# Graph attention with routed experts: another order of the work on VectorE, ScalarE and GpSimd in the attention steps, and another front

## The diff under test

Three of the four lists are put in another order, and `class` on VectorE is done one step later. For the last group but one, `classify` is called within `choose`. In the front, the second part of the row statistics and of the layer norm's scalars, and ScalarE's rounding of the layer 1 weights, change places, and the adjacency of units 2 and 3 is issued among the chunks of x.

```diff
-ACT_ORDER = (... ("norm2", 3), ("scores0", 0), ("ranks", 5), ("qkv1", 1), ("rows_h1", 2), ("probs0", 0))
+ACT_ORDER = (... ("norm2", 3), ("ranks", 5), ("scores0", 0), ("qkv1", 1), ("rows_h1", 2), ("probs0", 0))
 DVE_ORDER = (("qkv1", 2), ("rows_h1", 3), ("probs0", 1), ("scores1", 2), ("rows_x", 0), ("output", 3),
-             ("sums0", 1), ("qkv0", 0), ("probs1", 2), ("slots", 6), ("gate", 4), ("scores0", 0), ("rows_h0", 1), ("sums1", 2),
-             ("class", 4))
-POOL_ORDER = (("rows_x", -1), ("root2", 3), ("halves2", 3), ("book", 5), ("scatter", 6))
+             ("sums0", 1), ("qkv0", 0), ("slots", 6), ("class", 5), ("probs1", 2), ("rows_h0", 1), ("scores0", 0),
+             ("sums1", 2), ("gate", 4))
+POOL_ORDER = (("root2", 3), ("rows_x", -1), ("scatter", 6), ("halves2", 3), ("book", 5))
...
 # SyncE
                 for k in range(2, XCH):
+                    if k % 2 == 0 and k < 6:
+                        sp.wait_ge(mask_set, k // 2)
+                        adjacency(1 + k // 2)
                     x_chunk(k)
...
                 def next_adjacency(u, r):
-                    if u >= 2:
+                    if u >= 4:
...
-                next_adjacency(2, 2)
...
 # ScalarE, rows_hi
                         nc.scalar.activation(dst[:, 0, :], src, ACT.Copy).then_inc(hi[BANK[work]], 1)
-                        if u == 0:
-                            layer_1_weights()
-                            layer_norm_root(act, 1)
...
 # ScalarE, end of qkv_hi
+                    if (l, u) == (0, 0):
+                        layer_norm_root(act, 1)
+                        layer_1_weights()
...
 # VectorE, before the steps
                 dve.wait_ge(b_ready, 2)
+                row_statistics(per, LN_ENDS[1])
...
 # VectorE, rows_lo
-                        if u == 0:
-                            row_statistics(per, LN_ENDS[1])
-                            layer_norm_sums(dve, 1)
...
 # VectorE, end of qkv_lo
+                    if (l, u) == (0, 0):
+                        layer_norm_sums(dve, 1)
...
 # VectorE, end of choose
+                    if j == LAST_GROUP - 1:
+                        classify(u, r)
+
+                def next_classes(u, r):
+                    if u // 2 != LAST_GROUP - 1:
+                        classify(u, r)
...
-                    "class": classify,
+                    "class": next_classes,
```

More of the change, by code:

```diff
@@ L37 @@
 LAST = 6
-ACT_ORDER = (("rows_x", 0), ("scores1", 2), ("qkv0", 0), ("probs1", 2), ("rows_h0", 1), ("norm2", 3), ("scores0", 0),
-             ("ranks", 5), ("qkv1", 1), ("rows_h1", 2), ("probs0", 0))
+ACT_ORDER = (("rows_x", 0), ("scores1", 2), ("qkv0", 0), ("probs1", 2), ("rows_h0", 1), ("norm2", 3), ("ranks", 5),
+             ("scores0", 0), ("qkv1", 1), ("rows_h1", 2), ("probs0", 0))
 DVE_ORDER = (("qkv1", 2), ("rows_h1", 3), ("probs0", 1), ("scores1", 2), ("rows_x", 0), ("output", 3),
-             ("sums0", 1), ("qkv0", 0), ("probs1", 2), ("slots", 6), ("gate", 4), ("scores0", 0), ("rows_h0", 1), ("sums1", 2),
-             ("class", 4))
-POOL_ORDER = (("rows_x", -1), ("root2", 3), ("halves2", 3), ("book", 5), ("scatter", 6))
+             ("sums0", 1), ("qkv0", 0), ("slots", 6), ("class", 5), ("probs1", 2), ("rows_h0", 1), ("scores0", 0),
+             ("sums1", 2), ("gate", 4))
+POOL_ORDER = (("root2", 3), ("rows_x", -1), ("scatter", 6), ("halves2", 3), ("book", 5))
 SP_ORDER = (("rows_x", -3), ("halves2", 3))
```

## What the kernel has to compute

```python
# x (64, 128, 128) float32, adj (64, 128, 128) int32
def _graph_mha(x, adj_mask, Wq, bq, Wk, bk, Wv, bv):      # 4 heads of 32
    q = (x @ Wq + bq).reshape(B, N, 4, d); k = ...; v = ...
    scores = jnp.einsum('bqhd,bkhd->bhqk', q, k) * scale
    scores = jnp.where(adj_mask[:, None, :, :], scores, NEG_INF)
    attn = jax.nn.softmax(scores, axis=-1)
    return jnp.einsum('bhqk,bkhd->bqhd', attn, v).reshape(B, N, Hd)
...
n  = _layernorm(x)
h0 = _graph_mha(n, adj > 0, Wq0, bq0, Wk0, bk0, Wv0, bv0)
x1 = concatenate((n, h0))
h1 = _graph_mha(x1, adj > 0, Wq1, bq1, Wk1, bk1, Wv1, bv1)
x  = x + relu(concatenate((x1, h1)) @ Wout + bout)
# then per token: gate, the best 2 of 8 experts, each D -> 256 -> D with exact gelu
x  = x + ffn(_layernorm(x))
```

## Baseline

| what | value |
|---|---|
| median of 3 runs | 707.91 us (707.79 to 708.9) |
| the profiled execution | 707.56 us, its span in the trace 705.8 us |
| busy over the span | PE 548.2, DVE 543.1, ACT 454.4, POOL 430.1 us |
| granted TensorE clock, mean of the span | 0.902 of full speed |
| 200 to 300 us, attention steps | PE 85.43, DVE 83.94, ACT 70.45, POOL 68.86 us busy, clock 0.90 |
| 520 to 705 us, expert tiles | PE 138.29, DVE 122.94, ACT 103.77, POOL 100.07 us busy, clock 0.95 |

### Its profile

One profiled execution on the slowest core, in us unless ns is written; L12 is line 12 of the kernel. 1 busy time (PEld: TensorE's weight loads), 2 busy tenths in 40 slices (PEclk: granted clock), 3 DMA queues, 4 the chain that ended last, 5 costly groups with the idle time before them and its releaser, 6 DMA issues. The chain is left out here.

```text
span 705.8 us, 22716 instructions
## 1 busy us (share of the span) xinstructions
PE 548.2 (78%) x8307; PEld 462.0 (65%) x8307; DVE 543.1 (77%) x1599; ACT 454.4 (64%) x1397; POOL 430.1 (61%) x852
## 2 busy tenths in 40 slices
PE   2788778989889879898798987986228887878882
PEld 1566566767677667676676766774228787878881
DVE  5689888888888987988878888786617677776772
ACT  3588586857767677686785867765216565666651
POOL 4061928777585675866757668547724656566663
PEclk9699899989989998998998999998559999999997
DMA  7988601110120110211112011011124444454420
GB/s 216 236 292 279 206 9 48 33 48 19 46 57 23 50 33 33 57 23 48 33 37 59 17 48 41 18 41 24 40 83 111 103 114 108 110 110 102 96 60 2
DMA packets 94286, 54.95 MB, mean 78 GB/s; under 512 B 48074, under 2 KB 90477, under 8 KB 94178
## 3 DMA queue, kind: packets, MB, share of 16 engines
q1 hardware_dynamic: 75882, 27.50, 17.3%
q0 software_dynamic: 5984, 13.13, 5.6%
q10 hardware_dynamic: 12312, 12.87, 5.5%
HBM read 17.78 MB, written 27.55 MB: 64 GB/s over the span
## 5 line engine op out<-in xcount | busy, mean ns | idle before, releaser
L765 ACT ACTIVATE pr<-bS,nmax 128x128 f32<-128x128 f32 x512 | 138.5, 379 | 59.9 <-DVE nmax L926 59.3
L685 POOL DMA_INDIRECT out<-ysum,rows x91 | 100.1, 1100 | 77.9 <-DVE ysum L1112 55.9
L926 DVE TENSOR_REDUCE nmax<-bS 128x4 f32<-128x512 f32 x128 | 81.9, 681 | 10.6 <-PE bS L1188 10.1
L1217 PE MATMUL bT<-ident,pr 128*128 128x128 f32 x512 | 75.8, 295 | 4.4 <-ACT pr L765 4.2
L672 POOL DMA_INDIRECT slots<-pay,slot x64 | 64.3, 1005 | 20.9 <-issue 19.7
L1099 DVE CAST staged<-staged 128x512 f16<-128x512 f32 x91 | 42.6, 468 | 43.6 <-ACT staged L843 39.5
L1217 PEld LDWEIGHTS bT<-ident,pr 128*128 128x128 f32 x512 | 64.4, 155 | 6.3 <-ACT pr L765 6.1
L1101 DVE TENSOR_TENSOR staged<-staged 128x512 f16<-128x512 f32 x91 | 63.0, 692 | 3.1
L843 ACT ACTIVATE staged<-bQ,bcols 128x128 f32<-128x128 f32 x124 | 35.3, 368 | 43.3 <-PE bQ L352 43.3
L627 POOL TENSOR_SCALAR ve<-mv 128x4 f32<-128x4 f32 x15 | 3.5, 233 | 75.9 <-DVE mv L967 75.8
L352 PE MATMUL bQ<-staged,experts 128*128 128x128 f16 x372 | 26.4, 222 | 28.0 <-issue 20.2
(11 more groups left out here) (272 smaller groups left out, 2077.7 us busy)
## 6 DMA issues: line engine op xcount, KB each, us to landing
slots<-blank ACTq DMA_DIRECT2D x5, 1496.0 KB, 6.9
rows<-slots SPq DMA_DIRECT2D x22, 264.0 KB
slots<-blank ACTq DMA_DIRECT2D x3, 1632.0 KB, 10.9
adj<-in_adj SPq DMA_DIRECT2D x32, 128.0 KB, 2.7
xs<-in_x SPq DMA_DIRECT2D x7, 512.0 KB, 7.5
staged<-slots SPq DMA_TRANSPOSE x91, 2.5
out<-ysum,rows POOLq DMA_INDIRECT x91, 2.5
staged<-in_L_ffn_W SPq DMA_DIRECT2D x1, 1024.0 KB
```

Of the source, the lines that this page charges most:

```text
L685: nc.gpsimd.indirect_dma_start(flat, bass.IndirectOffsetOnAxis(rows[i // SET % SETS][:, i % SET, D:D + 1].bitcast(U32), 0), ysum[k][:, :], ...
L765: last = nc.scalar.activation(pr[l][r][:, j, a, :], bS[j][:, a * T:(a + 1) * T], ACT.Exp, bias=nmax[l][r][:, j, a:a + 1])
L926: nc.vector.tensor_reduce(nmax[l][r][:, j, :], bS[j][:, :].rearrange("p (a k) -> p a k", k=T), axis=AX.X, op=ALU.max, negate=True).then_in ...
L1217: last = nc.tensor.transpose(bT[j][:, a * T:(a + 1) * T], pr[l][r][:, j, a, :], ident[:, :])
```

## Measured

The kernel now needs 6.3% less time.

The changed kernel takes 664.4 us in the median (663.44 to 664.74, 4 runs) against 708.4 us (707.79 to 709.91, 4 runs) for the kernel before on the same chip: 0.937 of its time, 95% interval 0.9352 to 0.9388. That is 44.0 us less. The profiled execution took 664.64 us, its span in the trace is 662.9 us and the mean granted clock 0.95, where it was 0.902.

The account below looks back on a forecast made before the run. It took TensorE and VectorE, both about 85% busy, as taking turns, with TensorE waiting 2.6 us per pair for h0T. 1.8 us over 15 pairs (27 us) plus 1 us for the front: 707.9 - 28 is 680 us, range 666 to 700.

Parts of the forecast that it names:

- TensorE waits for h0T, and h0T comes some 2.7 us sooner: Long attention step: TensorE's wait for h0T's low half, 2.6 us per pair, nearly vanishes as h0T starts 2.7 us sooner.
- Class moves to the short step, where VectorE idles for q1T, and costs nothing there: VectorE's class work, about 0.9 us, moves into the short step's 2.07 us idle; the short step gains nothing.
- I count 1.8 us of the 2.6 us per pair: Gain counted per pair of long and short step, out of TensorE's wait for h0T: 27 us over 15 pairs.
- h0T ahead of the maxima: VectorE's long step: h0T goes behind the slots, ahead of gate and maxima; maxima and exponentials also come about 1 us sooner.
- The booking on GpSimd and the slots that need it meet: GpSimd's booking comes about 0.8 us later, VectorE asks for the place tile 1.3 us sooner; summed, they meet.
- the 718 us of a booking that comes too late: Strongest way to slower: booking 2.5 us later than meeting stalls VectorE every pair, about 718 us; slower given 0.09.
- 15 pairs: Number of pairs of long and short attention steps over which 1.8 us each was counted: 27 us.
- the front gives 1 us: The front, ahead of the attention steps: 1 us gained, a guess without a row.
- The copy of the ranks ahead of the exponentials: nothing: ScalarE's copy of the ranks ahead of the exponentials fills a wait of ScalarE; no gain was counted.

## Afterwards

### Why the gain was larger than predicted

The main cause: in every second ("long") step of the attention pipeline VectorE delivered the low half of h0T late (layer 0's result, which TensorE needs for the projections of layer 1), TensorE stood still for 2.16 us and then ran at a granted clock of 0.51 for 3.5 us or more, so that its products came late and VectorE itself had to wait. The new order of VectorE's list ends the pause, the slow stretch is gone, and 40.0 of the 42.9 us between the two traces come from the 12 pairs of steps between unit 7 and unit 31. Shown by filling the pause of the old kernel with 18 useless matmuls per pair and changing nothing else: 681.63 against 707.93 us, with the clock at 1.00 and the long step at 13.90 us where it was 15.5 or 16.6 us, 16.1 between them. That is 26 of the 44 us. VectorE's new list alone on the old kernel took 667.78 us, 14 us less than with the pause filled: with the clock up in both, the exponentials get their maxima sooner and the class work goes into the short step. The last 3 us belong to the rest of the change, and are the least sure part; all the rest without VectorE's list took 707.35 us, a ratio of 0.9982 (0.9962 to 1.0001).

Point by point. "Gate" is VectorE's choice of the best experts, "class" its turning of that choice into pairs of experts, "slots" its reading of the booking that GpSimd makes:

- "TensorE waits for h0T, and h0T comes some 2.7 us sooner": right. It comes 2.78 us sooner in its step, and the wait of 31.4 us in 24 steps is gone.
- "Class moves to the short step, where VectorE idles for q1T, and costs nothing there": right but for 0.12 us. The short step went from 12.93 to 13.05 us.
- "I count 1.8 us of the 2.6 us per pair" that TensorE waits for h0T: this is the step that failed. A pair gained 3.33 us. The pause was taken as the most that could be gained, and a part of it was taken off without a row for it; but the pause by itself cost little: filled with useless work, which brings TensorE's own work no sooner, it left the long step 2.2 us shorter. What cost was the stretch at a granted clock of 0.51 that came with it. It was there that VectorE waited 0.18 us for k1T and 0.71 us for v and then, in smaller gaps, behind them. The page's line of the granted clock, at 8 or 9 tenths nearly all through the attention, and the mean of 0.90 for 200 to 300 us had it in sight. VectorE's long step without its waits is 12.68 us and 0.93 us of class, 13.6 us by this estimate and 13.48 us by the run that measured it, about 2.5 us under 16.1; and what class takes comes off on top, which the sum left out.
- The parts of it, each from a kernel of its own: 16.1 to 13.90 us with the pause filled; 13.48 us with only the gate's work put behind the maxima, where the clock stays at 1.00 too; 12.68 us with all of VectorE's new list, in which class is in the short step. They can't be had in any order. Class moved by itself, with the pause filled, gained nothing (a ratio of 0.9654 where filling alone had 0.9635): VectorE then waited 1.05 us for q1T, since ScalarE was still at exponentials whose maxima stood behind the gate.
- "h0T ahead of the maxima": that exchange alone took 686.92 us, and the gate's work put behind both, without the exchange, 677.27 us. So the exchange, which the prediction put first, is not the larger part. What the exchange adds when the gate's work already stands behind wasn't tried.
- "The booking on GpSimd and the slots that need it meet": right. Counted from the start of the long step the booking ends 0.5 us later than before and the slots start 1.2 us sooner; the place tile is ready 0.28 us ahead of its use, and the 718 us of a booking that comes too late did not occur.
- "15 pairs" and "the front gives 1 us": 12 pairs between units 7 and 31 gave 40.0 us and all before unit 7 gave 2.9 us, about 3 where 1 was guessed. With VectorE's new list alone, and the old front, unit 7 starts as early (107.02 us against 107.79 us), so the front's own share isn't shown.
- "The copy of the ranks ahead of the exponentials: nothing": no run speaks against it, since all of the change without VectorE's list took 707.35 us; the copy was not tried alone. GpSimd's list seems worth something once: with VectorE's list alone the root waited behind the next unit's rows in the step after unit 8, which took 17.56 us where it takes 13.05 us with the whole change. That is a reading of two traces; neither list was tried by itself on top.

From 100 to 400 us the mean granted clock is 0.91 before and 1.00 after.

### What to carry to other kernels

Where TensorE waits for another engine once per step, look at the granted clock of that very stretch and at the length of the same matmul before and behind the pause: the slow stretch that comes with a pause can cost where the pause itself doesn't (here 2.2 us of the long step), and it can be tried by filling the pause with useless matmuls before any list is reordered. Small side work on a shared engine goes behind what releases other engines (the gate's work behind the maxima and h0T took the kernel to 677.27 us), and moving a second piece pays only if the engine that it frees isn't then waiting for the first (class moved by itself, with the pause filled, left VectorE waiting 1.05 us for q1T and gained nothing). Bound the gain of a step by the busiest engine's own work (13.5 us here, for 16.1) and not by the wait that the list of waits shows.

### What the runs showed of the hardware

- The length of one pause of TensorE didn't tell whether the granted clock fell. With h0T exchanged with the maxima it was 0.50 from 284 to 286 us, behind a pause of 0.96 us in the long step, and 1.00 through the short step with its pause of 1.20 us; with the long step's pause filled, one short step had a pause of 2.35 us and a clock of 1.00. With the gate's work behind the maxima the long step had a pause of 0.58 us and a clock of 1.00. What decides it isn't shown.
- Behind two pauses of the same 2.16 us in the kernel before the granted clock was 0.51 for 3.5 us in one long step and for 5.8 us in the next, where it was 0.52 already over the last 1.1 us of the pause. The second step took 1.1 us more with the same work.
- The fall alone need not cost: with h0T exchanged with the maxima the long step had a clock of 0.88, where the shorter kind of before had 0.89, and was 1.1 us shorter than it, 14.38 us for 15.52. The one wait in VectorE's timeline of it is 0.58 us for q1T, which ScalarE rounds behind the exponentials.
